# Expert words read earlier on TensorE, and gate rows stored tile by tile from GpSimd's queue

### What does this kernel compute?

```python
def _L0_ffn_ref(x, tile_sigs, W, b):          # 8 experts, one per token
    scores = jnp.einsum('bsd,td->bst', x, jnp.sign(tile_sigs))
    idx = jnp.argmax(scores, axis=-1)
    all_out = jnp.einsum('bsd,tde->bste', x, W) + b[None, None]
    out = jnp.take_along_axis(all_out, idx[:, :, None, None], axis=2)
    return out[:, :, 0, :]
xn = _layernorm(x, axis=-1)
# layernorm, projection, convolution, chunked scan with cumulative sums, gate z, projection
s = _L0_attn_ref(xn, ...)
g = _silu(_L0_ffn_ref(xn, L0_ffn_tile_sigs, L0_ffn_W, L0_ffn_b))
x = x + s * g
```

### Which lines change?

TensorE reads its expert words between the third unit of the first projection and the cumulative sums. The store of each gate pair on SyncE becomes one store per tile on GpSimd, placed among its loads for the first sequence; the semaphores that count finished stores then count 32 for a pair in place of 16.

```diff
@@ SyncE
                 tile_load(n + FG, word)
-            if n % 2:
-                i = n // 2
-                sp.wait_ge(fsilu, n + 1)
-                sp.dma_start(gate_d[2 * i * P:2 * (i + 1) * P, :].rearrange("(i p) d -> p i d", p=P),
-                             gt[:, 2 * (i % 4):2 * (i % 4) + 2, :]).then_inc(g_stored[i % 4], 16)
@@ GpSimd
-            pool.wait_ge(fsilu, FG)
+            def gate_store(n):
+                pool.wait_ge(fsilu, n + 1)
+                pool.dma_start(gate_d[n * P:(n + 1) * P, :], gt[:, n % GT, :]).then_inc(g_stored[n // 2 % 4], 16)
+            for n in range(FG):
+                gate_store(n)
             pool.dma_start(xin[:, 0, :, :], x_g[0]).then_inc(seq0_loaded, 16)
...
-            for i in range(2):
-                pool.wait_ge(fsilu, 2 * FG * (i + 1))
-                pool.dma_start(eab[64 * i:64 * (i + 1), 0, :, :], ea_0[i].partition_broadcast(64)).then_inc(seq0_loaded, 16)
+            for n in range(FG, FT):
+                gate_store(n)
+                if n in (2 * FG - 1, 4 * FG - 1):
+                    i = n // (2 * FG)
+                    pool.dma_start(eab[64 * i:64 * (i + 1), 0, :, :], ea_0[i].partition_broadcast(64)).then_inc(seq0_loaded, 16)
             pool.wait_ge(seq0_loaded, 16 * 6)
...
                         for r in range(4):
-                            pool.wait_ge(g_stored[r], 16 * (FT // FG))
+                            pool.wait_ge(g_stored[r], 32 * (FT // FG))
@@ ScalarE
                     if not first and r % 2 == 0:
-                        act.wait_ge(g_stored[r // 2], 16 * q)
+                        act.wait_ge(g_stored[r // 2], 32 * q)
@@ TensorE
             x_in(0, 0, 2, True)
+            pe.wait_ge(te_ready, 1)
+            expert_words = [nc.tensor.value_load(te[0:1, q:q + 1], min_val=0, max_val=E ** FG - 1) for q in range(FT // FG)]
             pe.wait_ge(tb_ready, 1)
...
             for u in range(4, XT):
                 x_in(0, 0, u, True)
-            pe.wait_ge(te_ready, 1)
...
-            expert_words = [nc.tensor.value_load(te[0:1, q:q + 1], min_val=0, max_val=E ** FG - 1) for q in range(FT // FG)]
             def experts(q, more, first):
```

### What does the profiler show before the change?

How to read it: one execution, slowest core, us unless ns; L and a number is a source line. 1 busy time by engine, 2 the same in 40 slices (tenths; PEclk the granted TensorE clock), 3 DMA queues, 4 the chain that set the end, 5 groups by cost and what they waited for, 6 DMA issues and landing times.

```text
span 863.5 us, 16981 instructions
## 1 busy us (share of the span) xinstructions
PE 730.5 (85%) x5002; PEld 518.1 (60%) x5002; DVE 671.9 (78%) x1291; ACT 593.3 (69%) x1130; POOL 448.8 (52%) x543
## 2 busy tenths in 40 slices
PE   4575465478989999999999999999999999999983
PEld 3574432466866666656666666666666666665663
DVE  4999887532439798898979889897988889798862
ACT  5686733444666968778696877869687786878751
POOL 6386777310013645556464555645455564546553
PEclk9999997698999999999999999999999999999998
DMA  6876472586673040515224051432405132250410
GB/s 184 312 263 209 175 247 102 164 258 200 213 214 78 26 123 28 138 40 121 63 86 125 25 137 43 118 67 82 127 23 137 46 115 75 74 132 19 114 36 25
DMA packets 76811, 102.88 MB, mean 119 GB/s; under 512 B 10553, under 2 KB 60033, under 8 KB 76769
## 3 DMA queue, kind: packets, MB, share of 16 engines
q1 hardware_dynamic: 68593, 82.72, 33.3%
q0 software_dynamic: 7072, 18.83, 7.0%
q10 hardware_dynamic: 1104, 0.79, 0.3%
HBM read 64.94 MB, written 37.36 MB: 118 GB/s over the span
## 4 chain that ended last, share of the span: by engine, by line
PE 46%; DVE 17%; ACT 12%; issue 11%; POOL 7%; DMA 4%; SPq 2%; DVEq 0%; ACTq 0%; POOLq 0%
PE bank L1393 10%; PE bank L1258 7%; PE bank L1253 7%; DVE xc L986 7%; POOL sorted_scratch L452 5%; PE bank L1414 4%; PE bank L1407 3%; PE bank L1332 3%; ACT Em L702 3%; DMA ffn_x<-sorted_scratch 2%; PE bank L1321 2%; ACT sz L654 2%; PE bankL L1321 2%; ACT xsT L706 2%; ACT bank L720 2%
## 5 line engine op out<-in xcount | busy, mean ns | idle before, releaser
L986 DVE SCALAR_TENSOR_TENSOR xc<-bank,conv_w_scaled,xc 128x511 f32<-128x511 f32 (+2 forms) x288 | 213.9, 743 | 26.6 <-ACT xc L634 23.0
L544 POOL TENSOR_TENSOR y<-y,sz 128x512 f32<-128x512 f32 x48 | 61.2, 1275 | 173.5 <-DVE y L1119 173.5
L1253 PE MATMUL bank<-xT,w_in 128*128 128x512 f16 x576 | 142.5, 384 | 5.6 <-DVE xc L986 3.1
L1393 PE MATMUL bank<-w_out,y 128*128 128x256 f32 x512 | 124.8, 387 | 7.3 <-DVE BT L1042 3.9
L706 ACT ACTIVATE xsT<-bank 128x512 f32<-128x512 f32 x64 | 38.0, 594 | 112.4 <-PE bank L1332 112.4
L1393 PEld LDWEIGHTS bank<-w_out,y 128*128 128x128 f32 x512 | 95.0, 191 | 25.2 <-issue 6.8
L1258 PE MATMUL bank<-xT,w_in 128*128 128x512 f16 x372 | 90.7, 380 | 22.9 <-DVE S L1136 21.0
L1253 PEld LDWEIGHTS bank<-xT,w_in 128*128 128x128 f16 x576 | 57.0, 105 | 59.3 <-issue 8.0
L634 ACT ACTIVATE xc<-bank,conv_bias_all,conv_w_scaled 128x512 f32<-128x512 f32 x96 | 74.2, 774 | 22.0 <-PE bank L1253 21.2
L1037 DVE SCALAR_TENSOR_TENSOR Em<-Em,bank 128x1024 f32<-128x1024 f32 x64 | 77.4, 1210 | 5.9 <-ACT Em L702 5.9
L720 ACT ACTIVATE bank<-xc,D_by_channel 128x128 f32<-128x128 f32 x256 | 79.2, 366 | 0.0
(11 more groups left out here) (233 smaller groups left out, 1622.9 us busy)
## 6 DMA issues: line engine op xcount, KB each, us to landing
ea_by_channel<-ea_scratch SPq DMA_DIRECT2D x30, 512.0 KB, 8.3
ffn_x<-sorted_scratch SPq DMA_DIRECT2D x72, 128.0 KB, 2.7
gate_scratch<-ffn_gate SPq DMA_DIRECT2D x36, 256.0 KB, 2.9
xT_scratch<-xTs SPq DMA_DIRECT2D x16, 512.0 KB, 3.4
xT<-xT_scratch SPq DMA_DIRECT2D x16, 512.0 KB, 9.9
out<-ob SPq DMA_DIRECT2D x16, 512.0 KB, 10.7
xg<-in_L_attn_x SPq DMA_DIRECT2D x15, 512.0 KB, 4.8
xin<-in_L_attn_x SPq DMA_DIRECT2D x15, 512.0 KB, 3.5
```

The costliest lines, as they stand in the source:

```text
L986: nc.vector.scalar_tensor_tensor(xc[:, b, u, tap:], bank[u % 2][:, 0:SEQ - tap], cws[:, u, TAPS - 1 - tap:TAPS - tap], xc[:, b, u, tap:], ...
L1253: last = mm(bank[u % 2][:, :], wz[:, w, k, DI + u * P:DI + (u + 1) * P], xT[:, b, a, k, :], start=(i == 0), stop=(i == 3 * KT - 1))
L1393: last = mm(bank[3][:, 2 * P:], y[:, c, k, :], wo[:, k, :], start=(k == 0), stop=(k == ZT - 1))
```

### How fast was the old version?

| what | value |
|---|---|
| median of 3 runs (lowest, highest) | 863.55 (861.59, 863.60) |
| the profiled execution's own time | 865.63 |
| its span in the profile | 863.5 |
| TensorE busy, share of the span | 730.5, 85% |
| VectorE, ScalarE, GpSimd busy | 671.9, 593.3, 448.8 |
| mean granted TensorE clock | 0.975 of full speed |
| TensorE from 216 to 235: matmuls (9 a tile), busy | 175 in 19.0, so 0.98 a tile |
| TensorE's expert matmuls, first and last of the stage | 163.4 and about 250.2 |
| GpSimd, 12 plain stores of 32 KB (L469) back to back | 6.40, so 0.53 each |
| GpSimd, pitch of its row scatters (L452) | 1.26 |
| GpSimd, from 183.4 to 252.2 | busy 0.6 |

### What was predicted before the run?

The prediction took the expert stage to be bound by its late start and by SyncE's queue. Gains of 4.3 (start) and 10 (stage), less 1.5 on GpSimd, made about 13 us: 851 us, between 844 and 859.

### Faster or slower?

Run time went down by 1.5%.

The changed kernel takes 850.93 us (median of 4 runs, 847.39 to 853.46) against 863.58 (861.59 to 866.54) of the kernel before: 12.65 us less, a ratio of 0.9848 with a 95% interval of 0.9802 to 0.9894. The profiled execution took 850.32 with a span of 848.2; before it was 865.63 and 863.5, so this pair of profiles lies 15.3 us apart, 2.6 us more than the medians.

What follows compares the result with a forecast made beforehand.

Steps and rivals of the forecast that it cites:

- The issue time of SyncE: Expert stage: SyncE's 2.19 us a pair against TensorE's 1.96 sends loads out late; without stores about 1.75, gaining about 10 us.
- the 7 to 8 us that the prediction named: Expert stage: with the stores off SyncE, loads go out nearly eight tiles, 7 to 8 us, ahead, almost covering slow landings.
- a stage that loses 16 us: Expert stage before the change, 163.4 to 250.2 us: it loses 16 us against 72 x 0.98 = 71 us.
- tile waits of 10.3: Expert stage before the change: waits for tile loads that go out late and land in 7.67 us sum to 10.3 us.
- The start: Start of the expert stage: moving TensorE's nine word reads out of the chain of waits gains about 4.3 us.
- price of a word read: TensorE, before the expert stage: nine word reads take some 6.6 us, about 0.73 each.
- overrun VectorE's delivery by 2.3 us: Moved reads overrun TensorE's 4.28 us wait for VectorE by about 2.3 us; the convolution ends near 157.1 instead of 154.85.
- The stage's remaining loss: Expert stage after the change: it still loses 6 us against 71, where it lost 16 before.
- gate buffers held by stores behind a broadcast: GpSimd's queue: a store after a 512 KB broadcast may hold a gate buffer for another 1 us, taken off the gain.
- The far side: Slower case: a GpSimd store costs 1.26 us, not 0.53; stage ends some 4 us later, about 867 us; slower chance 0.06.
- Given back at the end: End of the expert stage: GpSimd's last store stands ahead of its release of the first sequence's sums, costing about 0.5 us.

### Why was the prediction right, and where its steps were off?

The time was forecast at 851 us between 844 and 859, and is 850.93. The direction, the size and the main mechanism held. That the number is met within 0.1 us is luck: the 95% interval of the ratio is about 4 us wide on either side, the two profiled executions lie 15.3 us apart, and steps of the sum were wrong or short. In what follows the expert stage is the stretch from the first expert matmul's start to the last one's.

**The cause.** The kernel is 12.65 us faster (ratio 0.9848, 0.9802 to 0.9894) mainly because SyncE issues the expert tiles' loads earlier, once the gate stores no longer share its queue. With the stores moved alone the kernel gained 10.8 us; with the word reads moved alone, 2.8. The expert stage went from 86.8 to 76.2 us; 72 tiles at TensorE's 0.98 are 70.6.

**The issue time of SyncE.** The prediction held that SyncE, which needs 2.19 us for two tiles' loads, a store and a block word, falls behind TensorE, which works off two tiles in 1.96. That was right, and without the store SyncE's pair took 1.70 to 1.76 us where nothing held it, as forecast (1.75). That is about half of the account. With TensorE's word reads moved and the stores left on SyncE the stage took 90.9 us; with SyncE's block words read ahead as well, so that a pair cost it 1.62 us, 83.6. In the other direction, one 1 KB transfer a pair added to the changed kernel, which put SyncE at 2.30 us or more a pair, brought the time back to 864.44 and left no gain (ratio 0.9993).

**What the prediction left out.** It told the loads' lateness by the issue time alone. The other part is the order: each store waited for its pair's silu, and the next two loads stood behind that wait. Putting each store one pair later on the same queue, after the words had been read ahead, took the stage from 83.6 to 77.1 us and the time from 856.40 to 848.86, as fast as the changed kernel although no store had left SyncE. The lead can be read off the traces. Before, the tile that was late beside the first broadcast took 7.67 us to land and TensorE waited 4.00 of them: it had been issued 3.7 us ahead of its use. After the change the same kind of load took 7.90 us and was waited for 0.78: a lead of 7.1, which is the 7 to 8 us that the prediction named.

Changed kernel, the chain of waits and TensorE's timeline, beside the first broadcast:

```profile
179.50 7.90 DMA ffn_x<-sorted_scratch
```

```profile
187.45 0.44 PE L1302 MATMUL bank<-ident,ffn_x 128*128 128x128 f32 x2 [0.78 <-DMA ffn_x<-sorted_scratch]
```

Kernel before, TensorE's timeline at the same place:

```profile
191.92 0.69 PE L1299 MATMUL bank<-ident,ffn_x 128*128 128x128 f32 x2 [4.00 <-DMA ffn_x<-sorted_scratch]
```

**The clock.** The prediction set a stage that loses 16 us beside tile waits of 10.3 and left the other 5 to 6 without a cause. Over the 70.6 us of its tiles TensorE was idle for 10.7 us and busy for 5.5 more, and of these 5.5 some 3 are matmuls at a lower clock behind two waits. TensorE sat idle from 187.9 to 191.9 and again from 207.7 to 211.7, and each time its granted clock then was about 0.50, the lower of its two levels, for some 3 us: from 191.92 to 195.50 it ran 18 matmuls, which take 1.95 us at the pace of 216 to 235. What the rest of the 5.5 consists of stays open. So a late tile cost its wait, and after a long wait slower matmuls too. In the single profiled executions:

| kernel | stage | TensorE idle | TensorE busy |
|---|---|---|---|
| before | 86.8 | 10.7 | 76.1 |
| word reads alone | 90.9 | 13.0 | 77.9 |
| word reads, block words read ahead | 83.6 | 6.9 | 76.7 |
| the same, each store one pair later on SyncE | 77.1 | 4.5 | 72.5 |
| stores on GpSimd alone | 74.7 | 1.6 | 73.1 |
| whole change | 76.2 | 2.6 | 73.6 |
| whole change, one 1 KB transfer a pair on SyncE | 84.0 | 5.9 | 78.1 |

A wait is not always followed by the fall: with the stores one pair later TensorE waited 2.9 us at one place, and the clock stayed at 1.00.

**The bytes and the queue.** They had no visible part: with the same stores on SyncE's queue, only issued one pair later and with the block words read ahead, the kernel was as fast as with the stores on GpSimd. The Trainium skill, DMA: Bandwidth & Descriptors, section Rules for kernel authors, says that spreading transfers over several issuing engines does not help bandwidth and only saves a sequencer's issue time. The traces agree that the second queue brought no bandwidth to the loads, as the median landing of a tile went from 2.7 to 3.7 us with the stores on GpSimd; beside the issue time they show the order of waits as a second saving, 6.5 us of stage.

**The start.** The prediction expected 4.3 us from the earlier word reads, and the first expert matmul did start 4.1 us earlier (159.31, before 163.44). Not all of it lasted: ScalarE's silu of the ninth tile was only 2.5 us earlier (171.07, before 173.58), since the clock stayed at 0.50 until about 163.5 in this trace and until 164.4 before, 6.4 and 3.0 us after the first transpose. The kernels of the experiments show 4.7 to 6.3 us there, the one with the late word reads 5.9, so the early start is not shown to be the reason; the kernel with the word reads moved alone gained 2.8 us (0.8 to 4.8). The prediction's price of a word read was right, 0.73 us. The step that failed was that the nine reads would begin when TensorE's array went idle and overrun VectorE's delivery by 2.3 us. They began at 126.5, while matmuls ran until 130.3, and ended by about 133.0; the cumulative sums started at 134.80, 0.15 us after VectorE's result, as before. The convolution's last step ended at 154.2, before 154.85, where the prediction had it at 157.1. The start is therefore bounded by the first tiles' landing, not by a convolution that ends later. The Trainium skill, Advanced Engine Details and Errata, section Engine Queue Depths, gives TensorE's queue a depth of 64 instructions. This trace agrees with a sequencer that runs ahead: about 17 matmuls of 0.216 us were left when the first word was read. No run here shows the depth itself.

**The stage's remaining loss.** Forecast at 6 us over 71 and measured at 5.6 (76.2 less 70.6). The prediction gave no working for the 6, and it is made up otherwise than it says: 2.6 us are TensorE's idle time, 2.3 of them beside the two 512 KB broadcasts, and 3.0 are busy time, of which some 2 lie in the first 4 us of the stage at the 0.50 clock. The prediction gave the gate buffers held by stores behind a broadcast 1 us; ScalarE waited 4.6 us for them. In TensorE's 2.6 us of idle time that wait and the waits for tiles (1.8 us) fall in the same places and can't be told apart.

**The far side.** The prediction's way to a slower kernel was a GpSimd that needs 1.26 us a store. It needed 0.54 at the median, as its plain stores had, and kept up with 0.98 us a tile.

**Given back at the end.** The prediction took 0.5 us off because GpSimd's last store stands ahead of its release of the first sequence's sums. The term was too small, and it does not show in the total. Of the 14.8 us by which the last expert matmul came earlier (235.48, before 250.26) nothing was lost in the main loop: by the time at which SyncE issued the last sequence's loads, the trace was still 15.6 us ahead. But SyncE, done with its tiles at 227.6, now issues 2 MB for the second sequence while the last gate stores run. GpSimd waited 6.6 us for them (before 0.9) and TensorE 1.4 us for GpSimd; with those loads held back until the stores had landed the waits were 0.6 and none, though that one execution was not shorter (851.48 us).

### What carries over to other kernels?

Where one queue holds loads and stores in one order, compare its time per step with the compute engine's, and then ask separately what each wait in it holds back: here a store's wait in front of the loads cost about as much of the stage (6.5 us) as slow issue did (7.3). Both can be mended without another queue, by reading addresses ahead while the queue is idle and by placing each store behind the loads that do not need it. Register reads that stand last before a stage belong where their engine's sequencer is ahead of its array. Where TensorE waits long for data, look at its granted clock behind the wait as well.

### What did the runs show of the hardware?

- TensorE's sequencer read nine words from SBUF (6.5 us in all, 0.73 us each) while the array went on with matmuls for the first 3.8 us of it.
- In the kernel before, TensorE's granted clock was about 0.50 from 191.9 to 195.5 us, behind 4.0 us without a matmul. With the whole change its longest idle time beside the same broadcast was 0.78 us, and the clock stayed at 1.00.
- The block word read on SyncE was slower behind a 1 KB transfer than behind a 256 KB one: from the end of that transfer's issue to the next load 1.02 us (212.04 to 213.06) against 0.82 (181.20 to 182.02 in the kernel before). The cause stays open.
- SyncE read all 36 block words ahead of its first load and kept them, while it would have waited for the scatters: that wait fell from 23.8 us to 4.5.
